# The head of a cross-attention kernel: constants shared out, keys first, value groups between the maxima

**Profiler page.** The page is one execution under the profiler, slowest core; times in us unless marked ns, Lnnn a source line. Parts: engine busy times, 40 slices in busy tenths (PEclk is TensorE's granted clock), DMA queues, the critical chain, the costliest instruction groups (busy, mean ns, idle before and its releaser), DMA issues.

```text
span 523.7 us, 15268 instructions
## 1 busy us (share of the span) xinstructions
PE 497.5 (95%) x5678; PEld 390.4 (75%) x5678; DVE 407.7 (78%) x725; ACT 384.2 (73%) x730; POOL 332.8 (64%) x295
## 2 busy tenths in 40 slices
PE   4988899999999999999999999999999999889997
PEld 3547568876887688868886888688868888756796
DVE  6994988778877887788778877887788657768774
ACT  3678767887788778877887789778877898327511
POOL 8687746884678567956785678567955799500000
PEclk9999999999999999999999999999999999999999
DMA  8867941415131513240324132413331320000000
GB/s 239 208 144 203 269 108 25 100 44 120 30 91 45 120 24 90 53 115 18 91 64 105 27 83 71 97 28 82 80 89 34 76 58 3 2 1 1 1 2 20
DMA packets 25194, 40.08 MB, mean 77 GB/s; under 512 B 4528, under 2 KB 9392, under 8 KB 25136
## 3 DMA queue, kind: packets, MB, share of 16 engines
q1 hardware_dynamic: 25136, 39.23, 30.3%
HBM read 13.79 MB, written 0.26 MB: 27 GB/s over the span
## 4 chain that ended last, share of the span: by engine, by line
PE 76%; DVE 16%; issue 4%; ACT 3%; DMA 1%; POOL 0%; ACTq 0%; DVEq 0%
PE bank L1092 12%; PE bank L1077 12%; PE bank L1106 9%; PE bank L1147 9%; PE bank L1163 9%; PE bank L1148 8%; PE bank L1173 5%; DVE max_part L723 4%; PE bank L1379 3%; DVE kv_hi L672 3%; DVE v L763 2%; PE bank L1387 1%; PE bank L1324 1%; PE bank L1057 1%; PE bank L1193 1%
## 5 line engine op out<-in xcount | busy, mean ns | idle before, releaser
L492 POOL TENSOR_TENSOR probs_lo<-probs,probs_hi 128x512 f16<-128x512 f32 x248 | 291.9, 1192 | 113.3 <-ACT probs_hi L546 109.5
L541 ACT ACTIVATE probs<-bank 128x512 f32<-128x512 f32 x256 | 154.7, 604 | 52.0 <-PE bank L1148 40.5
L723 DVE TENSOR_REDUCE max_part<-bank 128x1 f32<-128x512 f32 x256 | 165.8, 684 | 17.9 <-PE bank L1106 17.9
L546 ACT ACTIVATE probs_hi<-bank 128x512 f16<-128x512 f32 x248 | 149.4, 602 | 0.0
L1147 PE MATMUL bank<-q_both,k_st 128*128 128x256 f16 x512 | 125.8, 273 | 5.1 <-DVE q_both L783 3.2
L1148 PE MATMUL bank<-q_both,k_st 128*128 128x256 f16 x512 | 125.6, 272 | 0.0
L1163 PE MATMUL bank<-v,probs_hi 128*128 128x129 f16 x1024 | 99.3, 220 | 2.0 <-DVE probs_hi L868 2.0
L1106 PE MATMUL bank<-k_hi,q_pad 128*128 128x512 f16 x256 | 93.9, 378 | 2.5 <-DVE max_part L723 2.2
L1163 PEld LDWEIGHTS bank<-v,probs_hi 128*128 128x128 f16 x1024 | 76.6, 98 | 25.1 <-DVE probs_hi L868 3.0
L1173 PE MATMUL bank<-v,probs_lo 128*128 128x65 f16 x1024 | 71.1, 193 | 0.6 <-POOL probs_lo L492 0.4
L1148 PEld LDWEIGHTS bank<-q_both,k_st 128*128 128x128 f16 x512 | 49.9, 98 | 16.2
(11 more groups left out here) (183 smaller groups left out, 769.8 us busy)
## 6 DMA issues: line engine op xcount, KB each, us to landing
k_st<-k_hi SPq DMA_DIRECT2D x128, 128.0 KB, 2.3
k_st<-k_lo SPq DMA_DIRECT2D x64, 128.0 KB, 2.3
kv_raw<-in_w_kv SPq DMA_DIRECT2D x9, 256.0 KB, 2.7
w_sb<-in_w SPq DMA_DIRECT2D x1, 1280.0 KB, 13.2
q_raw<-in_w_q SPq DMA_DIRECT2D x9, 128.0 KB, 2.5
probs<-in_ctx_main SPq DMA_DIRECT2D x2, 512.0 KB, 5.9
probs<-in_ctx_tail SPq DMA_DIRECT2D x4, 256.0 KB, 6.6
v<-in_ctx_main SPq DMA_DIRECT2D x2, 512.0 KB, 10.0
```

Of the source, the lines that this page charges most:

```text
L492: pool.tensor_tensor(probs_lo[:, t % PROBS, :], probs[:, t % PROBS, :], probs_hi[:, t % PROBS, :], ALU.subtract).then_inc(lo_ready, 1)
L541: act.activation(probs[:, t % PROBS, :], score_b[t % 2][:, :], ACT.Exp).then_inc(probs_ready, 1)
L546: act.activation(probs_hi[:, t % PROBS, :], score_b[t % 2][:, :], ACT.Exp).then_inc(hi_ready, 1)
L723: dve.tensor_reduce(max_part[:, j % 4, j // 4:j // 4 + 1], banks[j % len(banks)][:, :], AX_X, ALU.max).then_inc(max_taken, 1)
```

**Starting point.**

- time, median of 3: 524.55 us (524.55 to 525.2)
- profiled execution: its time, its span: 525.43 us, 523.7 us
- busy: TensorE, VectorE, ScalarE, GpSimd: 95%, 78%, 73%, 64% of the span
- chain that ended last: TensorE, VectorE: 76%, 16%
- TensorE busy in 45 to 50, 50 to 55, 55 to 60, 60 to 65 us: 4.28, 4.57, 3.86, 4.18 of 5 us

**Task.**

```python
q = heads(layernorm(x) @ Wq)     # 16 heads of 64
k = heads(context @ Wk)          # context 4096 x 192
v = heads(context @ Wv)
attn = softmax((q @ k.T) * 64 ** -0.5)
x = x + (attn @ v) @ Wo + bo
```

**Patch.** The constants of the head are made by three engines: VectorE clears one block of `k_st` and `q_pad` before `x` arrives, GpSimd clears the other block, and the two rows of constants are placed by DMA from a small tile. VectorE splits the key weights before the layer norm is finished, and the value weights behind the first four maxima. The context remainders of parts two, three and four are made by VectorE behind the maxima of chunks 0, 2 and 4. On TensorE one key chunk stands ahead of each chunk's maxima from chunk 1 on, and the tiles of a value group stand between the four maxima products of chunks 2 to 7. Of the first eight score tiles VectorE makes three remainders and GpSimd five; GpSimd adds the bias to the residual, and ScalarE makes the main parts of the next pair's weights. Context parts three and four land in the buffers of the expert weights, whose loads wait for them.

```diff
+K_PLACES = (0, 1, 2, 3, 5, 7, 9, 11)
+V_PLACES = (4, 6, 8, 10, 12, 13, 14, 15)
+FIRST_DVE = (0, 2, 4)
...
-                flat = v_f32
-            at = (j % 2) * 2 * RESTACK
+                flat, at = (w1_sb, w3_sb)[j - 2][:, :, :, :].rearrange("p e c h -> p (e c h)"), 0
...
             load_ctx(0)
             sp_q.dma_start(q_raw[:, :, :], w_q[0]).then_inc(q_loaded, 16)
             load_ctx(1)
-            sp_q.dma_start(bo_all[:, :], bo.rearrange("(a d) -> a d", a=1).broadcast_to([P, D])).then_inc(bo_loaded, 16)
             load_ctx(2)
             load_ctx(3)
+            sp_q.dma_start(bo_all[:, :], bo.rearrange("(a d) -> a d", a=1).broadcast_to([P, D])).then_inc(bo_loaded, 16)
+            sp_q.wait_ge(consts, UNIT_CONSTS)
+            sp_q.wait_ge(zeros_ready, 1)
+            for row, which in ((HD, A2), (0, B2)):
+                sp_q.dma_start(k_st[row:row + 1, which, :].bitcast(F32).rearrange("p (a n) -> p a n", n=HD),
+                               repeated(units[0:1, :], M // 2 // HD)).then_inc(units_placed, 16)
...
+            wait_ctx_split(sp_q, RESTACKS - 1)
...
-            const(pool.memset(k_st[:, A2:B2 + 1, :].rearrange("p a m -> p (a m)").bitcast(F32), 0.0))
+            const(pool.memset(units[:, :], MAX_UNITS))
+            const(pool.memset(k_st[:, B2, :].bitcast(F32), 0.0))
             const(pool.memset(q_both[:, :, A2:B2 + 1, :], 0.0))
-            const(pool.memset(q_pad[:, :, :], 0.0))
-            const(pool.memset(k_st[HD:HD + 1, A2, :].bitcast(F32), MAX_UNITS))
-            const(pool.memset(k_st[0:1, B2, :].bitcast(F32), MAX_UNITS))
...
             def keys_lo(c):
-                pool.wait_ge(copied, c + 1)
+                m = K_PLACES[c]
+                pool.wait_ge(copied, m + 1)
                 sl = tokens(CHUNK * c, CHUNK)
-                pool.tensor_tensor(k_lo[:, sl], copy_buffer(c), k_hi[:, sl], ALU.subtract).then_inc(k_lo_ready, 1)
+                pool.tensor_tensor(k_lo[:, sl], copy_buffer(m), k_hi[:, sl], ALU.subtract).then_inc(k_lo_ready, 1)
                 pool.wait_ge(k_lo_ready, c + 1)
 
-            for j in range(1, RESTACKS):
-                split_tail(j)
-                keys_lo(2 * j - 2)
-                keys_lo(2 * j - 1)
-            wait_ctx_split(pool, RESTACKS - 1)
-            const(pool.memset(v[:, :, :, 2 * HD:2 * HD + 1], 1.0))
-            keys_lo(CHUNKS - 2)
-            keys_lo(CHUNKS - 1)
-            for g in range(POOL_V):
-                pool.wait_ge(copied, CHUNKS + g + 1)
-                pool.tensor_tensor(v_part(g, 0), copy_buffer(CHUNKS + g).rearrange("p (t n) -> p t n", n=HD),
+            def values_lo(g):
+                m = V_PLACES[g]
+                pool.wait_ge(copied, m + 1)
+                pool.tensor_tensor(v_part(g, 0), copy_buffer(m).rearrange("p (t n) -> p t n", n=HD),
                                    v_part(g, HD), ALU.subtract).then_inc(v_lo_ready, 1)
                 pool.wait_ge(v_lo_ready, g + 1)
+
+            const(pool.memset(v[:, :, :, 2 * HD:2 * HD + 1], 1.0))
+            split_tail(1)
+            keys_lo(0)
+            keys_lo(1)
+            split_tail(2)
+            keys_lo(2)
+            keys_lo(3)
+            values_lo(0)
+            split_tail(3)
+            keys_lo(4)
+            values_lo(1)
+            keys_lo(5)
+            values_lo(2)
+            keys_lo(6)
+            values_lo(3)
+            keys_lo(7)
+            values_lo(4)
+            values_lo(5)
 
             def step(p, t, first=False, last=False):
 
                 wait_hi(pool, p, t, last)
                 if not first:
                     pool.wait_ge(lo_weighed, p * TILES + t + 1 - PROBS)
+                with_former = first and t - 1 in FIRST_DVE
+                if with_former:
+                    pool.wait_ge(first_lo_ready, FIRST_DVE.index(t - 1) + 1)
                 pool.tensor_tensor(probs_lo[:, t % PROBS, :], probs[:, t % PROBS, :], probs_hi[:, t % PROBS, :],
-                                   ALU.subtract).then_inc(lo_ready, 1)
+                                   ALU.subtract).then_inc(lo_ready, 2 if with_former else 1)
 
             for t in range(HEAD):
-                step(0, t, True)
+                if t not in FIRST_DVE:
+                    step(0, t, True)
+                if t == 1:
+                    pool.wait_ge(bo_loaded, 16)
+                    for h in range(NQ):
+                        ins = pool.tensor_tensor(xs[:, h, :], x_in[:, h, :], bo_all[:, :], ALU.add)
+                    ins.then_inc(x_added, 1)
...
-                act.copy(ctx_hi[:, sl], main).then_inc(ctx_hi_ready, 1)
-                act.copy(ctx_st[:, sl], tail).then_inc(ctx_hi_ready, 1)
+                if j == 0:
+                    act.copy(ctx_hi[:, sl], main).then_inc(ctx_hi_ready, 1)
...
+            def first_keys(c):
+                m = K_PLACES[c]
+                act.wait_ge(kv_ready, m + 1)
+                act.activation(k_hi[:, tokens(CHUNK * c, CHUNK)], kv_b[m % 2][:, :], ACT.Copy,
+                               scale=1.0 / W_SCALE).then_inc(k_hi_ready, 1)
+                copy(m, kv_b[m % 2])
+
+            def first_values(g):
+                m = V_PLACES[g]
+                act.wait_ge(kv_ready, m + 1)
+                if g == 0:
+                    act.wait_ge(consts, ALL_CONSTS)
+                act.activation(v_part(g, HD), kv_b[m % 2][:, :].rearrange("p (t n) -> p t n", n=HD), ACT.Copy,
+                               scale=1.0 / W_SCALE).then_inc(v_hi_ready, 1)
+                if g < POOL_V:
+                    copy(m, kv_b[m % 2])
+
+            def weights_hi(at, done, made):
+                act.wait_ge(kv_loaded, 32)
+                act.wait_ge(kv_ready, made)
+                act.activation(kv_hi[:, at:at + 2 * P], kv_raw[:, at:at + 2 * P], ACT.Copy,
+                               scale=W_SCALE).then_inc(done, 1)
...
             split_ctx(0)
             split_ctx(1)
-            for j in range(2, RESTACKS):
-                keys(0, 2 * j - 4, False)
-                keys(0, 2 * j - 3, False)
-                split_ctx(j)
-            for c in range(CHUNKS - 4, CHUNKS):
-                keys(0, c, False)
-                if c < CHUNKS - 2:
-                    stack_first(c - CHUNKS + 4)
-            for g in range(POOL_V):
-                values(0, g, False)
+            first_keys(0)
+            first_keys(1)
+            first_keys(2)
+            split_ctx(2)
+            first_keys(3)
+            first_values(0)
+            split_ctx(3)
+            first_keys(4)
+            first_values(1)
+            stack_first(0)
+            first_keys(5)
+            first_values(2)
+            stack_first(1)
+            first_keys(6)
+            first_values(3)
+            first_keys(7)
+            first_values(4)
+            weights_hi(0, wk_split, K_PLACES[CHUNKS - 1] + 1)
+            first_values(5)
             act.wait_ge(rows_ready, 1)
             act.wait_ge(q_stacked, 4)
             act.copy(q_stack(0)[0:1, B2, :], max_b[0][0:1, 0:N]).then_inc(q_stacked, 1)
             for t in range(HEAD):
-                if t < POOL_V:
-                    act.wait_ge(v_lo_ready, t + 1)
-                else:
-                    act.wait_ge(k_lo_ready, CHUNKS)
+                wait_copy_used(act, PROBS + t if PROBS + t < CHUNKS + POOL_V else t)
                 step(0, t, True)
                 if t == 1:
-                    values(0, GROUPS - 2, False)
+                    first_values(GROUPS - 2)
                 if t == 3:
-                    values(0, GROUPS - 1, False)
+                    first_values(GROUPS - 1)
+                if t == 5:
+                    weights_hi(2 * P, wv_split, CHUNKS + GROUPS)
...
+            def weights_lo(n, at, done):
+                sl = slice(at, at + 2 * P)
+                dve.wait_ge(done, n * 2 + 1)
+                dve.scalar_tensor_tensor(kv_lo[:, sl], kv_raw[:, sl], W_SCALE, kv_hi[:, sl],
+                                         ALU.mult, ALU.subtract).then_inc(done, 1)
+
             def split_weights(n, at, done, made=None):
                 dve.wait_ge(kv_loaded, n * 16 + 16)
                 if made is not None:
                     dve.wait_ge(kv_ready, made)
                 sl = slice(at, at + 2 * P)
                 dve.tensor_scalar(kv_hi[:, sl], kv_raw[:, sl], W_SCALE, None, ALU.mult).then_inc(done, 1)
-                dve.wait_ge(done, n * 2 + 1)
-                dve.scalar_tensor_tensor(kv_lo[:, sl], kv_raw[:, sl], W_SCALE, kv_hi[:, sl],
-                                         ALU.mult, ALU.subtract).then_inc(done, 1)
-
+                weights_lo(n, at, done)
+
+            dve.memset(k_st[:, A2, :].bitcast(F32), 0.0)
+            dve.memset(q_pad[:, :, :], 0.0).then_inc(zeros_ready, 1)
             dve.wait_ge(x_loaded, 16)
             for h in range(NQ):
                 link(dve.bn_stats(stats[:, h, :], x_in[:, h, :]))
                 link(dve.bn_aggr(mean_var[:, h, :], stats[:, h, :]))
```

(163 more changed lines are left out.)

**Forecast.** VectorE was taken to set the pace in the first 65 us, before TensorE's loop over head pairs. Terms -4.2 + 6.1 - 1.5 + 0.3 = +0.7 us gave 525.2 us, between 522.4 and 527.4.

**After the run.** The edit cost 1.7% of the run time.

The changed kernel takes 535.34 us (median of 5, 533.73 to 535.65) against 524.7 us before (5 runs, 524.55 to 525.44). The ratio is 1.0169, 95% interval 1.0147 to 1.0191: 1.7% slower, clear of the noise, where 0.7 us more was forecast. The profiled execution took 533.73 us, with a span of 532.0 us against 523.7 us.

A forecast was written before the change was run, and what follows sets the result against it.

The forecast's parts named there:

- the stretch of the maxima: Head, first to last maximum over the key chunks, 23.6 us long before: forecast to grow by about 6.1 us.
- the first maximum: Head, start of the maxima at 20.29 us: forecast about 4.2 us sooner, at about 16.1, limited by the first context part's landing.
- behind the first scores: After the first scores: sharing out the residual and weight conversions frees about 1.5 us; one more ScalarE conversion costs 0.3 us.
- these waits of VectorE: Between the maxima, behind parts three and four's late remainders: VectorE waits for one key chunk and handshakes, about 1.5 us, twice.
- one more remainder: Between the maxima: the stretch takes in one more context remainder on VectorE, 1.33 us.
- 2 us for the value weights: Between the maxima: the stretch takes in VectorE's work on the value weights, about 2 us.
- the landing of the context: Ahead of the first maximum: the first context part's landing stops that maximum from coming sooner than about 16.1 us.
- a conversion on ScalarE: Behind the first scores: one more conversion on ScalarE costs 0.3 us.
- The strongest way to a slower kernel: Head: first maximum only 2.5 us sooner, VectorE's memsets and GpSimd holding each other up; 527 us; slower overall had chance 0.35.

**Why the prediction missed.**

The main cause of the loss: VectorE makes the context remainders of parts two, three and four behind the maxima of a chunk, while TensorE needs them for the key chunk that stands ahead of the next maxima. TensorE stands still for 2.97, 2.66 and 2.65 us until each is ready, then VectorE waits for TensorE. With the three remainders put back ahead of the maxima, and all else of the change kept, the kernel took 523.96 us instead of 535.34, a ratio to before of 0.9962 (0.9939 to 0.9985). Made late in the kernel before, and nothing else changed, they cost a ratio of 1.0169 (1.0119 to 1.0219), as much as the whole change. Both directions agree: the late remainders are the loss, and the rest of the change is worth about 0.4%.

The prediction forecast 0.7 us more, and the profiled span grew by 8.3. Of the 7.6 us between, the stretch of the maxima holds 3.7, the first maximum 2.1, the way from the last maximum to the first exponential 0.8, the clock in the first eight tiles 0.7 and the end 1.4; a larger gain than forecast behind the first scores took 1.2 back.

**The stretch of the maxima.** The prediction named these waits of VectorE and added 6.1 us for the stretch: 1.33 us for one more remainder, 2 us for the value weights and two waits of 1.5 us (these make 6.3, not 6.1). It grew by 9.83 us, from 23.57 to 33.40. The step that failed is the size of the waits: 3.0 us were forecast, and VectorE's idle time between the first and the last maximum grew by 6.06 us, from 1.69 to 7.75 (sums over its timelines). The work itself came out near its forecast only in sum: the value weights took 0.70 us, and the three remainders 5.28 us in place of 2.54 us for two. Two things were missing from the waits. The first is the clock: behind three of four gaps of 2.5 to 3 us TensorE ran at a granted clock near 0.5, its 1.2 GHz level, so that the five products of the seventh key chunk took 2.29 us instead of half of 2.16, and VectorE's wait there was 2.86 us. With idle products in the gaps, and every wait for data kept, the clock stayed at 1.00, the two waits measured 1.59 us each, near the 1.5 us forecast, and the stretch 30.66 us: 2.74 us of the growth are the clock's. The Trainium skill, "TensorE: Matmul & The Clock Gate", section "What's actually happening", says that the throttled state is the default and that activity releases it; the trace agrees in part, with 0.50 at 24 to 26 us behind the gap that ended at 22.21 us, but 1.00 at 32 to 34 us behind the gap of 2.66 us that ended at 31.72 us. What made that gap different stays open. The second is a third wait: part two's remainder was counted with its 1.33 us, but not with the wait behind it, where VectorE stood idle for 1.41 us ahead of the second chunk's maxima. Its late place costs about 2.7 us in all, give or take 1.5: with part two's remainder put back and the two others late the ratio was 1.0117 instead of 1.0169.

**The first maximum.** The prediction brought it forward by 4.2 us; it came 2.11 us sooner. The work ahead of it did shrink as argued. The key weights' main part took 0.29 us instead of 1.97: before, it had ended with a GpSimd memset beside it (8.20 + 1.97 against 8.19 + 1.83 us). The Trainium skill, "SBUF — State Buffer", section "Who interferes with whom", says that VectorE in its two-port mode and GpSimd lock each other out of a shared pair of ports for a whole instruction; these two rows agree. What failed is the landing of the context: the prediction took it from one profile and counted the first part alone. Both parts landed later in the profile of the changed kernel than in the one before: ScalarE could start on the first at 10.47 us instead of 8.77, and on the second at 15.21 instead of 13.33. The second counts, since ScalarE takes its instructions in order and this part stands ahead of the first key chunk. ScalarE waited 2.75 us for that part to land, split it, and only then took the keys (ScalarE's timeline of the changed kernel, then the second part's row in the kernel before).

```profile
15.21 1.05 ACT L566 CAST ctx_st<-probs 128x1024 f16<-128x1024 f32 x1 [2.75 <-DMA probs<-in_ctx_tail]
...
17.11 0.59 ACT L603 ACTIVATE k_hi<-bank 128x512 f16<-128x512 f32 x1
```

```profile
13.33 1.04 ACT L533 CAST ctx_hi<-probs 128x1024 f16<-128x1024 f32 x1 [2.57 <-DMA probs<-in_ctx_tail]
```

The 1.7 and 1.9 us by which the parts came later would be most of the 2.1 us that were missed: an estimate from these rows, as no run held the landing fixed. The change need not be the reason: in the kernel before with its remainders made late, whose loads were those of before, the two parts were taken at 10.54 and 15.62 us. Over the six profiles the first was taken at 8.77 to 11.39 us, and the profile before had the earliest. Why is open.

**From the last maximum to the first exponential.** The prediction put nothing here; the way took 0.84 us longer, of which 0.41 us is the clock. VectorE's negated maxima took 1.08 us in the changed kernel and 0.17 us before:

```profile
51.83 1.08 DVE L794 TENSOR_SCALAR neg_max<-max 128x4 f16<-128x4 f32 x1
```

They end at 52.91 us, and GpSimd's remainder of a value group, which began at 51.77 us, ends at 52.89. With the three remainders put back the negated maxima still took 1.07 us, again ending with such a remainder of GpSimd; no run moved that away.

**Behind the first scores.** The prediction gained 1.5 us by taking the residual and weight conversions off VectorE and lost 0.3 us for a conversion on ScalarE. Measured: the first eight tiles took 1.01 us longer, of which 0.71 us is the clock (9.03 us with the gaps filled, 9.74 without); the other 0.3 us equals the forecast, though no run shows that the conversion is its cause. From there to the last exponential 2.66 us were won, and the gain was under-sized by 1.2 us. It does not hang on the remainders: with all three put back this stretch took 391.81 us, and in the kernel before with the three made late 394.43, against 391.82 in the changed kernel and 394.48 before. Which of the moved pieces earns it was not taken apart.

**The end.** 1.39 us came behind the last exponential, where nothing was changed, at idle products that ran slowly in some executions (last section).

The strongest way to a slower kernel was put down to the first maximum alone: only 2.5 us sooner, because VectorE's memsets and GpSimd hold each other up, at 527 us. The first maximum did come only 2.11 us sooner, but the rows show the context's landing on its path and not that hold-up, so the rival's first step came true without its reason. The waits that the prediction had itself described, with the clock that they cost, were the larger risk.

**What to carry to other kernels.**

A piece of work that another engine needs for something ahead in its program order must be ready before that point; moving it behind the consumer of an earlier step makes two engines wait in turn, and each late piece is paid by itself. A gap on TensorE can also cost what follows it: where the granted clock falls behind it, as it did here behind three of four gaps of 2.5 to 3 us, price the products behind it at the 1.2 GHz level, and look whether the gap can be closed before filling it (filling the gaps with idle products won back about 6 of 11 us here, moving the three remainders back all of it). When a step ahead of a stage is shortened, look which engine takes the stage's first result, what stands ahead of that in its queue, and how far the landing of its input varies between profiles.

**What the runs showed of the hardware.**

The granted clock of the windows does not always tell TensorE's pace. In the kernel before, the first key products started 0.42 us apart, twice as far as later ones of the same size (0.21 us from 18.79 us on), in a window that says 1.00 (timeline of TensorE, then the window):

```profile
16.81 0.63 PE L1077 MATMUL bank<-ctx_hi,kv_hi 128*128 128x512 f16 x1
17.23 0.63 PE L1077 MATMUL bank<-ctx_lo,kv_hi 128*128 128x512 f16 x1
```

```profile
16.00:18.00 2.00, 2.00 (x13) 1.27 (x12) 1.94 (x4) 0.00 (x0) 1.80 (x1) 1.00 1.03 283
```

In the kernel before with its context remainders made late, whose program is the same up to there, these products started at the same 16.81 us and ran 0.21 us apart from 17.14 us on. What sets this apart was not tried.

And a fall of the clock can come and go between profiled executions at a place that no edit touched. Behind the last tiles 34 idle products took 3.69 us in the changed kernel, where the granted clock was 0.66 at 460 to 465 us, and 2.06 us in the one with filled gaps, as in the kernel before:

```profile
459.85 3.69 PE L1106 MATMUL bank<-ident_h 128*128 128x128 f16 x34
```

```profile
455.17 2.06 PE L1106 MATMUL bank<-ident_h 128*128 128x128 f16 x34
```

The profiled execution with all remainders put back had the slow form too (3.56 us), and it was still the fastest of all. So gaps in the head do not decide it alone. What does was not tried; it is worth about 1.5 us in a span, and the medians of several runs hold it in unknown shares.
